# Blank rows issued from ScalarE's queue in attention, row copies moved within preparation, keys loaded ahead of queries

## The chip, the core and the metric

The kernel runs on one core of one Trainium2 chip. The metric is the device time of one execution in microseconds (us). A core has five engines with an instruction stream each: TensorE (PE; its weight loads are listed as PEld), VectorE (DVE), ScalarE (ACT), GpSimd (POOL) and SyncE (SP). They run side by side and meet only at semaphores. SP, ACT and POOL also issue DMA transfers; an engine that issues one is held for the time of the issue, and the transfer runs on by itself until it raises its semaphore.

## The reference, cut to what matters

Two transformer layers over 8 sequences of 512 tokens with 128 features; the change touches only the first layer. Its attention and its mixture of experts both read the normalised input:

```
xn = layernorm(x)
q, k, v = xn @ Wq.T + bq, xn @ Wk.T + bk, xn @ Wv.T + bv     # 16 heads of 8
o = softmax(q k^T / sqrt(128)) v ;  attn = o @ Wo.T + bo
xf = rmsnorm(xn) * ln_w
logits = xf @ Wg + bg ; two experts of 8 per token, softmax of their logits
y_e = (silu(xf @ W1a_e + b1a_e) * (xf @ W1b_e + b1b_e)) @ W2_e + b2_e
x = x + attn + sum over chosen experts of weight * y_e
```

The second layer (attention over heads, a quantised MLP) follows.

## The kernel before

The program is a row of stages. `prep` (preparation) and `attention` come first, then the experts together with the second layer. Each stage ends with a barrier of all engines, in which POOL also clears the stage's semaphores (L119).

**Preparation** goes through the 8 sequences ("images" here, c = 0 to 7), every engine with a loop of its own (`pipelined`, which writes the first and last steps out and loops over the rest). For image c DVE normalises one image ahead (`norm(c + 1)`: `xc` L347, `xnS` L355, `xfS` L363). PE transposes `xnS` and `xfS` of image c (L427), multiplies by the weights for q and k (L433), v (L437) and the router (L444). ACT copies the two transposes out of PSUM (`xnT` L267, `xfT` L271; these are the row copies), then adds the bias to q and k (`qk32`, L278). q and k are each split into three bf16 parts. Part 1 is a copy on ACT (L281). Its rest is taken on POOL for q (L324) and on DVE for k (L399). Part 2 is a copy of the rest on ACT (L284; q first, then k). Part 3 is the rest of the rest, on POOL for q (L327) and on DVE for k (L406). So within an image ACT runs: xnT, xfT, q32, q part 1, k32, k part 1, q part 2, k part 2; the next image's xnT comes after k part 2. POOL also makes the rms scales for several images at a time and `xf_tok` (L318), and DVE adds the bias to v (L393) and to the logits (L402). The tile `part` has two halves, used in turn; ACT waits for the parts of image c - 2 to be written (`s_scr`) before it writes into them again.

SP writes the parts of each image to DRAM (`qscr`, `kscr`; 4 transfers of 96 KB, L234), waiting for part 3 of q, then for part 3 of k. After image 1 it loads the keys of image 0 for attention (L179), after images 3 and 5 the two halves of the queries of image 0 (L174). At the end of each step it copies one eighth of the blank rows from DRAM to DRAM into `xs` (759 KB, L242): `xs` is the buffer in which attention later scatters token rows by expert, and the rows that no token takes must be blank. After the last step SP waits for all part writes and for all blank copies to land (L244 to L246). This is the end of preparation.

**Attention** takes each image in 16 steps (u = 0 to 15). A group g is four steps and four heads. In a step PE makes four score products (L933), four products from which DVE takes row maxima for the group two ahead (L913 and L718), and applies probabilities to values (L945). ACT makes the four exponentials (L642). At u % 4 == 1 ACT negates a group's maxima (L648), POOL splits them into three bf16 rows (L156, L593, L597), and SP loads these rows into `QZ` (`load_max`, three small transfers, L554), where the next group's scores need them. The products of maxima for the *next* image begin at u = 8 of an image (g = 2); there PE waits until all 18 loads of the next image's queries and keys have landed (`s_qk`).

In image b SP issues, in this order: the maxima rows for group 1, the 12 query loads of image b + 1, the maxima rows for group 2, the 6 key loads of image b + 1, and the maxima rows that follow. Before the first of these loads it waits until image b - 1 no longer uses the buffers (`s_sc`). From image 2 on POOL scatters token rows into `xs` (L610), after it has waited for the places to be known (`s_placed`).

## Time and profile before

| | |
|---|---|
| median of 3 runs | 1116.48 us (1114.50, 1116.48, 1122.83) |
| the profiled execution | 1114.24 us, of which the span of instructions is 1112.4 us |
| busy over the span | PE 86%, DVE 77%, ACT 63%, POOL 59% |
| preparation | 0 to 93.87 us of the span |
| attention's first images, from the first probabilities applied to values in one image to that in the next | 52.90 us (image 0), 51.63, 51.77, 52.33, 51.01, 51.20, 51.31 (image 6) |

The profile is one execution. Times in it are microseconds from the start of the span. A timeline row gives the start, the duration, the engine, the line of the kernel, the operation with output and inputs, and the count of instructions merged in the row; in brackets stands how long the engine had been idle before, and who ended that idle time. Rows of a DMA queue (SPq, ACTq) give the time that the issue took on that engine. The landing is not in them.

### The profile page before, as it was taken

The numbers are of one execution on the slowest core, as the hardware profiler recorded it, in microseconds if no ns is written. First come the engines' busy times: TensorE is split into PE (matmuls) and PEld (weight loads), VectorE is DVE, ScalarE is ACT, GpSimd is POOL, SyncE is SP. The second block draws the span as 40 slices with busy tenths as digits, with TensorE's granted clock in tenths as the row PEclk, the third lists the DMA queues.
The fourth block names the chain that finished last, engine by engine and source line by source line (L and its number), as shares of the span: only waits on it lengthen the run. The fifth ranks groups of instructions, "written<-read, shape, count | busy, mean of one in ns | idle before, by whom it ended". The sixth has DMA issues, their size and how long they took to land.

```text
span 1112.4 us, 16710 instructions
## 1 busy us (share of the span) xinstructions
PE 952.3 (86%) x4773; PEld 539.4 (48%) x4773; DVE 859.3 (77%) x1412; ACT 702.1 (63%) x1278; POOL 655.7 (59%) x619
## 2 busy tenths in 40 slices
PE   3675989999899999997599999989278999999994
PEld 2451223232333333332477767777146667776773
DVE  6575889988788888784577677777269999999992
ACT  4461666767676767676567767766156766767751
POOL 6751111144443334333457777776549999999894
PEclk9785899999999999999699999999679999999996
DMA  3673303040303132200534444432330111100000
GB/s 99 187 218 108 65 11 59 2 73 16 74 24 74 31 57 43 48 17 1 161 91 139 129 114 141 134 112 68 71 38 1 30 28 25 19 6 10 11 5 15
DMA packets 77802, 70.96 MB, mean 64 GB/s; under 512 B 14425, under 2 KB 68444, under 8 KB 76828
## 3 DMA queue, kind: packets, MB, share of 16 engines
q1 hardware_dynamic: 63324, 55.50, 19.6%
q0 software_dynamic: 12384, 14.04, 5.7%
q8 instruction: 35, 0.57, 0.2%
q10 hardware_dynamic: 2016, 0.50, 0.2%
q14 instruction: 43, 0.35, 0.1%
HBM read 50.86 MB, written 24.96 MB: 68 GB/s over the span
## 4 chain that ended last, share of the span: by engine, by line
POOL 19%; issue 14%; PE 7%; DMA 6%; DVE 2%; ACT 2%; SPq 0%; POOLq 0%; DVEq 0%; ACTq 0%
DMA ytok<-yt_e,dest_e 5%; POOL ytok L1152 5%; POOL pv L1478 4%; POOL hu L1496 2%; POOL w_lo_e L1146 2%; POOL prod L161 2%; PE ps L1293 2%; PE ps L1294 1%; PE ps L1295 1%; POOL xu L1459 1%; ACT w_hi_e L1175 1%; POOL rstd L1442 1%; POOL on L1489 1%; PE ps L1786 1%; POOL x_tok L1451 1%
## 5 line engine op out<-in xcount | busy, mean ns | idle before, releaser
L718 DVE TENSOR_REDUCE mx_a<-ps 128x1 f32<-128x512 f32 x512 | 323.5, 683 | 74.8 <-PE ps L913 73.0
L642 ACT ACTIVATE PR_a<-ps 128x512 f32<-128x512 f32 x512 | 272.3, 600 | 107.2 <-PE ps L933 99.9
L913 PE MATMUL ps<-KS,QZ 96*128 96x512 bf16 x512 | 202.6, 398 | 25.7 <-PEq L119 13.7
L933 PE MATMUL ps<-QZ,KS 99*128 99x512 bf16 x512 | 193.9, 384 | 11.1 <-ACT PR_a L642 9.4
L156 POOL TENSOR_TENSOR mrow_a<-nm_a,unit_col 16x128 bf16<-16x128 f32 x32 | 12.5, 389 | 252.7 <-ACT nm_a L648 252.7
L1478 POOL TENSOR_TENSOR pv<-ex,qkv 128x2048 f32<-128x2048 f32 x32 | 150.6, 4708 | 11.8 <-ACT ex L1709 11.7
L913 PEld LDWEIGHTS ps<-KS,QZ 96*128 96x128 bf16 x512 | 50.1, 98 | 187.8 <-DVE mx_a L718 136.7
L945 PE MATMUL ps<-PR_a,VA 128*32 128x512 f32 x1024 | 136.6, 605 | 0.7 <-ACT PR_a L642 0.7
L1146 POOL TENSOR_TENSOR w_lo_e<-raw_e,w_hi_e 128x512 fp32r<-128x512 f32 x69 | 88.7, 1301 | 62.3 <-ACT w_hi_e L1175 61.9
L1786 PE MATMUL ps<-prod,ident 128*128 128x256 f32 x512 | 114.2, 381 | 8.2 <-issue 7.5
L1152 POOL DMA_INDIRECT ytok<-yt_e,dest_e x92 | 94.9, 1032 | 31.5 <-issue 24.0
L1786 PEld LDWEIGHTS ps<-prod,ident 128*128 128x128 f32 x512 | 96.0, 190 | 24.2 <-issue 11.6
L1293 PE MATMUL ps<-x_hi_e,w_hi_e 128*128 128x512 f32 x184 | 79.4, 432 | 17.6 <-DVE h_e L1242 17.6
L1591 DVE TENSOR_REDUCE o<-pv 128x128 f32<-128x2048 f32 x32 | 72.2, 2258 | 12.7 <-POOL pv L1478 12.7
L933 PEld LDWEIGHTS ps<-QZ,KS 99*128 99x128 bf16 x512 | 49.8, 98 | 62.8 <-ACT PR_a L642 22.1
L1214 ACT CAST h_hi_e<-h_e 128x512 fp32r<-128x512 f32 x92 | 57.0, 620 | 36.1 <-DVE h_e L1242 36.1
L1242 DVE SCALAR_TENSOR_TENSOR h_e<-ps,bias_e,act_a_e 128x512 f32<-128x512 f32 x92 | 68.6, 745 | 12.2 <-ACT act_a_e L1193 11.6
L610 POOL DMA_INDIRECT xs<-xf_tok,place x64 | 62.7, 980 | 20.8 <-issue 16.2
L1279 DVE TENSOR_TENSOR h_lo_e<-h_e,h_hi_e 128x512 fp32r<-128x512 f32 x92 | 74.0, 805 | 0.1
L1294 PE MATMUL ps<-x_lo_e,w_hi_e 128*128 128x512 f32 x184 | 73.1, 398 | 0.0
L1295 PE MATMUL ps<-x_hi_e,w_lo_e 128*128 128x512 f32 x184 | 73.1, 397 | 0.0
L161 DVE TENSOR_TENSOR prod<-ps,qkv 128x1792 f32<-128x1792 f32 x32 | 63.2, 2014 | 5.3 <-ACT qkv L1688 5.2
(239 smaller groups left out, 1778.6 us busy)
## 6 DMA issues: line engine op xcount, KB each, us to landing
QZ<-qscr SPq DMA_DIRECT2D x96, 64.0 KB
xs<-in_blank SPq DMA_DIRECT2D x8, 759.0 KB, 6.6
xt_e<-xs SPq DMA_DIRECT2D x23, 264.0 KB, 3.7
raw_e<-in_W1a SPq DMA_DIRECT2D x23, 256.0 KB, 2.9
raw_e<-in_W1b SPq DMA_DIRECT2D x23, 256.0 KB, 3.4
raw_e<-in_W SPq DMA_DIRECT2D x23, 256.0 KB, 3.6
x_tok<-ytok POOLq DMA_DIRECT2D x14, 256.0 KB, 5.0
qscr<-part_p SPq DMA_DIRECT2D x16, 192.0 KB, 4.0
```

The lines of the kernel that those rows point to most:

```text
L161: return eng.tensor_tensor(dst.rearrange("p (d h g) -> p d h g", h=H, g=H)[:, d0:d1, :, :], q.rearrange("p (d h) -> p d h", h=H)[:, d0:d1, ...
L642: nc.scalar.activation(PR[:, u % 2, j, :], ps[:, pos % 3, :], ACT.Exp, scale=scale).then_inc(s_pr, 1)
L718: nc.vector.reduce_max(mx[:, g % 2, col:col + 1], ps[:, max_bank(g, u, i), :], AX.X).then_inc(s_mxr, 1)
L913: nc.tensor.matmul(ps[:, max_bank(g, u, i), :], q[:, qt * P:(qt + 1) * P], kk, start=True, stop=True).then_inc(s_mxp, 1)
L933: nc.tensor.matmul(ps[:, pos % 3, :], k[:, kt * P:(kt + 1) * P], q, start=True, stop=True).then_inc(s_sc, 1)
L945: last = nc.tensor.matmul(ps[32 * j:32 * j + 32, AVB, :], VA[:, p, kt * H + 4 * j + g, at:at + 32], PR[:, u % 2, j, :], start=(g % 2 == 0 ...
L1146: nc.gpsimd.tensor_tensor(w_lo[s % NB][:, n, :], raw[s % 2][:, n, :], w_hi[s % NB][:, n, :].bitcast(FP32), ALU.subtract).then_inc(s_wlo, 1)
L1152: nc.gpsimd.indirect_dma_start(out=ytok[:, :], out_offset=bass.IndirectOffsetOnAxis(ap=dest[:, s % 4, i:i + 1], axis=0), in_=yt[:, s % 2, ...
L1293: nc.tensor.matmul(out, hi, m_hi, start=start, stop=False)
L1294: nc.tensor.matmul(out, hi, m_lo, start=False, stop=False)
L1478: nc.gpsimd.tensor_tensor(pv[:, k, :].rearrange("p (h d g) -> p h d g", d=D, g=H), ex[:, j % 2, k, :].rearrange("p (h g) -> p h g", g=H).u ...
L1786: last = nc.tensor.matmul(ps[:, SC, k * HH:(k + 1) * HH], ident[:, :], prod[:, j % 2, k, d * HH:(d + 1) * HH], start=d == 0, stop=d == D - 1)
```

## The change

Four edits:

1. SP no longer issues the blank copies in preparation. ACT issues them in attention, four in image 0 and four in image 1, at u = 2, 6, 10 and 14, after the first two exponentials of the step. POOL waits for all eight before the first scatter, in image 2.
2. Preparation no longer waits for the part writes at its end. `part` and `s_scr` outlive the stage, and SP waits for the writes in attention, before it loads the keys of image 1.
3. In preparation ACT copies xnT and xfT of image c + 1 between the part-1 copies and the part-2 copies of image c (`rows_T`).
4. In attention SP loads the six key transfers of image b + 1 first, ahead of the maxima rows for group 1, and all twelve query transfers right behind these rows.

```diff
         def prep(v_all, xf_tok, lg, part, QZ, KS, VA, s_qk, s_scr):
...
-                part = t("part", [P, 2, 2, 3, T], BF16)
...
                         def step(c, p, turn, edge):
...
-                            part_rows = span(c, NS * CH // B)
-                            sp.dma_start(xs[part_rows, :], a["blank"][part_rows, :]).then_inc(s_cleared, 16)
                         pipelined(sp, B, 2, B, 0, step)
-                        for p in range(2):
-                            sp.wait_ge(s_scr[p], WRITES * B // 2)
-                        sp.wait_ge(s_cleared, 16 * B)
...
-                        def step(c, p, turn, edge):
-                            late = edge is None or edge >= 2
+                        def rows_T(c, p, late):
                             act.wait_ge(s_tn, c + 1)
                             if late:
                                 act.wait_ge(s_v, c - 1)
...
                             nc.scalar.mul(xfT[:, p, :], ps[:, 1, :], lnw[:, 0:1]).then_inc(s_xfT, 1)
+
+                        def step(c, p, turn, edge):
+                            late = edge is None or edge >= 2
                             if late:
                                 act.wait_ge(s_scr[p], turn() * WRITES)
...
                                 nc.scalar.copy(part[:, p, n, 0, :], qk32[:, p, n, :]).then_inc(s_1, 1)
+                            if edge is None or edge < B - 1:
+                                rows_T(c + 1, 1 - p, edge is None or edge >= 1)
                             for n, (s_r, s_2) in enumerate(((s_qr, s_q2), (s_kr, s_k2))):
                                 act.wait_ge(s_r, c + 1)
                                 nc.scalar.copy(part[:, p, n, 1, :], qkr[:, n, :]).then_inc(s_2, 1)
+                        rows_T(0, 0, False)
                         pipelined(act, B, 2, 2, 2, step)
...
         def attention(v_all, xf_tok, lg, QZ, KS, VA, s_qk, s_scr, scale):
...
                             for g in range(G):
                                 if edge == B - 1 and g == G - 1:
                                     break
+                                if g == 0 and edge != B - 1:
+                                    if edge == 0:
+                                        for half in range(2):
+                                            sp.wait_ge(s_scr[half], WRITES * B // 2)
+                                    if edge != 0:
+                                        sp.wait_ge(s_sc, b * 64)
+                                    load_qk(sp, QZ, KS, s_qk, b + 1, 1 - p, (1,))
                                 load_max(b * 4 + (g + 1), (g + 1) % 2, (g + 1) % 4, p if g < 3 else 1 - p)
-                                if g < 2 and edge != B - 1:
-                                    if g == 0 and edge == 0:
+                                if g == 0 and edge != B - 1:
+                                    if edge == 0:
                                         sp.wait_ge(s_zero, 1)
-                                    if g == 0 and edge != 0:
-                                        sp.wait_ge(s_sc, b * 64)
-                                    load_qk(sp, QZ, KS, s_qk, b + 1, 1 - p, (g,))
+                                    load_qk(sp, QZ, KS, s_qk, b + 1, 1 - p, (0,))
...
                                 if b == 2 and g == 0:
                                     pool.wait_ge(s_placed, 1)
+                                    pool.wait_ge(s_cleared, 16 * 8)
...
+                        def blank_rows(n):
+                            rows = span(n, NS * CH // 8)
+                            act.dma_start(xs[rows, :], a["blank"][rows, :]).then_inc(s_cleared, 16)
...
+                                if edge in (0, 1) and u % 4 == 2:
+                                    blank_rows(4 * edge + u // 4)
```

What this does to the order on the engines, at three places. First SP at the end of preparation, images 6 and 7: before,

```order
L234 DMA qscr<-part_p 64x3x512 x2
L234 DMA kscr<-part_p 64x3x512 x2
L242 DMA xs<-in_blank 16x12144
L234 DMA qscr<-part_p 64x3x512 x2
L234 DMA kscr<-part_p 64x3x512 x2
L242 DMA xs<-in_blank 16x12144
L222 UNCONDITIONAL_BRANCH
```

and with the change (the part writes of images 5, 6 and 7, with the query loads of image 0 between the first two):

```order
L231 DMA qscr<-part 64x3x512 x2
L231 DMA kscr<-part 64x3x512 x2
L175 DMA QZ<-qscr 8x8x512 x6
L231 DMA qscr<-part 64x3x512 x2
L231 DMA kscr<-part 64x3x512 x2
L231 DMA qscr<-part 64x3x512 x2
L231 DMA kscr<-part 64x3x512 x2
L219 UNCONDITIONAL_BRANCH
```

The blank copies are gone from between the writes and from behind the last one. Then ACT in preparation, images 0 and 1: before,

```order
L267 COPY xnT_p<-ps 128x512
L271 ACTIVATE xfT_p<-ps,lnw 128x512
L278 ACTIVATE qk_p<-ps,bqk_p 128x512
L281 CAST part_p<-qk_p 128x512
L278 ACTIVATE qk_p<-ps,bqk_p 128x512
L281 CAST part_p<-qk_p 128x512
L284 CAST part_p<-qkr_p 128x512 x2
L267 COPY xnT_p<-ps 128x512
L271 ACTIVATE xfT_p<-ps,lnw 128x512
```

and with the change:

```order
L258 COPY xnT_p<-ps 128x512
L262 ACTIVATE xfT_p<-ps,lnw 128x512
L272 ACTIVATE qk_p<-ps,bqk_p 128x512
L275 CAST part<-qk_p 128x512
L272 ACTIVATE qk_p<-ps,bqk_p 128x512
L275 CAST part<-qk_p 128x512
L258 COPY xnT_p<-ps 128x512
L262 ACTIVATE xfT_p<-ps,lnw 128x512
L280 CAST part<-qkr_p 128x512 x2
```

The next image's two row copies now stand ahead of this image's two part-2 copies. Last, SP in attention from the last weight load on, image 0: before,

```order
L564 DMA w_a<-in_w_down 128x352
L554 DMA QZ<-mrow_a 1x16x128 x3
L174 DMA QZ<-qscr 8x8x512 x12
L554 DMA QZ<-mrow_a 1x16x128 x3
L179 DMA KS<-kscr 24x4096
L179 DMA KS<-kscr 16x4096
L179 DMA KS<-kscr 8x4096
L179 DMA KS<-kscr 24x4096
L179 DMA KS<-kscr 16x4096
L179 DMA KS<-kscr 8x4096
L554 DMA QZ<-mrow_a 1x16x128 x9
```

and with the change:

```order
L561 DMA w_a<-in_w_down 128x352
L180 DMA KS<-kscr 24x4096
L180 DMA KS<-kscr 16x4096
L180 DMA KS<-kscr 8x4096
L180 DMA KS<-kscr 24x4096
L180 DMA KS<-kscr 16x4096
L180 DMA KS<-kscr 8x4096
L551 DMA QZ<-mrow_a 1x16x128 x3
L175 DMA QZ<-qscr 8x8x512 x12
L551 DMA QZ<-mrow_a 1x16x128 x9
```

The keys moved from behind the second set of maxima rows to ahead of the first, and the last load of a next image is now a query load, issued one group earlier than the last key load was.

## Rows read from the trace of the kernel before

**Rows 1.** Waits of the SP queue, 80 to 95 us (total us, times, longest)

```profile
SPq L246 <- DMA xs<-in_blank: 6.0, 1, 6.0
```

**Rows 2.** Timeline, end of preparation and start of attention

```profile
81.04 1.15 POOL L327 TENSOR_TENSOR part_p<-qkr_p,part_p 128x512 bf16<-128x512 f32 x1 [0.73 <-ACT part_p L284]
81.20 1.40 SPq L242 DMA_DIRECT2D xs<-in_blank  x1
81.72 1.02 DVE L406 TENSOR_TENSOR part_p<-qkr_p,part_p 128x512 bf16<-128x512 f32 x1 [0.58 <-ACT part_p L284]
82.64 1.26 SPq L234 DMA_DIRECT2D qscr<-part_p  x2
83.94 2.06 SPq L234 DMA_DIRECT2D kscr<-part_p  x2
86.05 0.81 SPq L242 DMA_DIRECT2D xs<-in_blank  x1
...
93.91 2.58 PE L913 MATMUL ps<-KS,QZ 96*128 96x512 bf16 x5 [13.72 <-PEq L119]
```

**Rows 3.** Blank copies on SP: issue ns (least/median/most), first and last start, time to landing

```profile
L242 SPq DMA_DIRECT2D xs<-in_blank x8: 558/642/1395, 27.9 to 86.1; - x8
...
DMA to landing us min/median/max: 4.9/6.6/7.9
```

**Rows 4.** Timeline, preparation, image 5's last copies to image 7's first

```profile
69.98 0.88 DVE L406 TENSOR_TENSOR part_p<-qkr_p,part_p 128x512 bf16<-128x512 f32 x1 [0.58 <-ACT part_p L284]
...
70.78 1.52 DVE L347 TENSOR_TENSOR xc_p<-x_tok,small_p 128x512 f32<-128x512 f32 x1
...
72.34 0.69 DVE L355 TENSOR_TENSOR xnS_p<-xc_p,small_p 128x512 f32<-128x512 f32 x1
...
73.07 0.69 DVE L363 TENSOR_TENSOR xfS_p<-xnS_p,small_p 128x512 f32<-128x512 f32 x1
...
73.68 0.68 DVE L393 TENSOR_TENSOR v_all<-ps,bv_p 128x512 f32<-128x512 f32 x1
...
74.31 1.02 DVE L399 TENSOR_TENSOR qkr_p<-qk_p,part_p 128x512 f32<-128x512 f32 x1
...
74.48 0.60 PE L427 MATMUL ps<-ident,xfS_p 128*128 128x128 f32 x4
74.82 1.17 ACT L284 CAST part_p<-qkr_p 128x512 bf16<-128x512 f32 x2 [0.54 <-POOL qkr_p L324]
...
76.37 0.69 ACT L271 ACTIVATE xfT_p<-ps,lnw 128x512 f32<-128x512 f32 x1
...
77.73 0.69 ACT L278 ACTIVATE qk_p<-ps,bqk_p 128x512 f32<-128x512 f32 x1 [0.68 <-issue]
```

**Rows 5.** Who waited for the key loads (L179): us, times

```profile
  PE ps L913: 9.9, 6
```

**Rows 6.** Timeline, u = 8 of attention's image 0

```profile
141.16 1.09 ACT L642 ACTIVATE PR_a<-ps 128x512 f32<-128x512 f32 x2
...
142.84 0.39 PE L913 MATMUL ps<-KS,QZ 96*128 96x512 bf16 x1 [1.69 <-DMA KS<-kscr]
...
143.37 1.89 DVE L718 TENSOR_REDUCE mx_a<-ps 128x1 f32<-128x512 f32 x3 [1.24 <-PE ps L913]
```

**Rows 7.** Timeline of the SP queue, attention's image 0

```profile
119.78 1.78 SPq L554 DMA_DIRECT2D QZ<-mrow_a  x3
121.60 9.23 SPq L174 DMA_DIRECT2D QZ<-qscr  x12
132.09 1.84 SPq L554 DMA_DIRECT2D QZ<-mrow_a  x3
133.98 2.38 SPq L179 DMA_DIRECT2D KS<-kscr  x6
```

**Rows 8.** Timeline of ACT, steps 2 and 3 of attention's image 0

```profile
125.59 2.07 ACT L642 ACTIVATE PR_a<-ps 128x512 f32<-128x512 f32 x4 [0.78 <-PE ps L933]
128.44 1.57 ACT L642 ACTIVATE PR_a<-ps 128x512 f32<-128x512 f32 x3 [0.78 <-PE ps L933]
```

More of the change, by code:

```diff
@@ L180, in load_qk, with prep @@
                             row += rows
-        def prep(v_all, xf_tok, lg, QZ, KS, VA, s_qk):
+        def prep(v_all, xf_tok, lg, part, QZ, KS, VA, s_qk, s_scr):
             with stage() as (st, sem):
@@ L218, in prep @@
                 s_q3, s_k3, s_vs, s_lgs = sem("q_part3"), sem("k_part3"), sem("v_stored"), sem("logits_stored")
-                s_scr = [sem(f"parts_written{p}") for p in range(2)]
-                WRITES = 16 * 4
                 with nc.Block() as block:
@@ L1832, in build @@
             s_qk = [v_stack.enter_context(nc.semaphore(f"qk_loaded{p}")) for p in range(2)]
+            s_scr = [v_stack.enter_context(nc.semaphore(f"parts_written{p}")) for p in range(2)]
             xf_tok = sb("xf_tok", [P, NT, XW], FP32, v_stack)
@@ L1835, in build @@
             lg = sb("lg", [P, NT, E], FP32, v_stack)
+            part = sb("part", [P, 2, 2, 3, T], BF16, v_stack)
             QZ = sb("QZ", [P, 2, 8, 2, T], BF16, v_stack)
@@ L1838, in build @@
             VA = sb("VA", [P, 2, TT * H, VW], FP32, v_stack)
-            prep(v_all, xf_tok, lg, QZ, KS, VA, s_qk)
-            attention(v_all, xf_tok, lg, QZ, KS, VA, s_qk, 1.0 / F ** 0.5)
+            prep(v_all, xf_tok, lg, part, QZ, KS, VA, s_qk, s_scr)
+            attention(v_all, xf_tok, lg, QZ, KS, VA, s_qk, s_scr, 1.0 / F ** 0.5)
         with stage() as (st, sem):
```

6 lines of the change are left out of this document (3 added, 3 removed).

## The prediction, made before the change was run

> **What bounds the kernel now.** I read the timeline of preparation first, then the waits of SP and of PE, then attention step by step. Two places in these stages stand still for a transfer.
>
> The first is the end of preparation. The last computation is DVE's part 3 of k, which ends at 81.72 + 1.02 = 82.74; POOL's part 3 of q ends at 82.19 [rows 2]. SP is still issuing a blank copy until 82.60. It then issues the last q writes until 83.90, the last k writes until 86.00 and the last blank copy until 86.86, and then waits 6.0 us for a blank copy to land [rows 1, 2]. PE's first product of attention starts at 93.91, after 13.72 us of idling [rows 2]. From the end of the wait (86.86 + 6.0 = 92.86) to that product is 1.05 us: barrier and semaphore clearing.
>
> The second is step u = 8 of an attention image, where PE may not start the next image's products before that image's 18 loads have landed. The keys were issued last. PE waited for them six times, 9.9 us in all [rows 5]. In image 0 the keys are issued until 133.98 + 2.38 = 136.36 and PE is let go at 142.84, after 1.69 us idle [rows 6, 7]. DVE lost 1.24 us there, because it still had earlier maxima to take. Outside these waits PE, DVE and ACT pace each other, and the change touches them little.
>
> **The change part by part.**
>
> *End of preparation.* With no wait for landings, the stage ends when SP has issued its last k write. Without the blank copy at 81.20, the two q writes start when q is ready, at 82.19, and take 1.26 [rows 2]: 83.45. The two k writes then take 1.26 if they are like the q writes, 2.06 as now, when they were queued behind more traffic: 84.7 to 85.5. I take the first, since that row's surroundings are nearer to a queue without blank copies. Plus 1.05: 85.8 instead of 93.9. **Gain 8.1, bounds 7.3 and 8.1.** The waits for part writes moved to SP in attention cost nothing: they stand ahead of key loads issued about 20 us later. In the order of the changed kernel nothing else is waited for at this barrier. Behind that wait on SP stand the maxima rows for group 1.
>
> *Row copies in preparation.* In the old order image 6's k part 2 waits for DVE: part 3 of k (0.88), xc (1.52), xnS (0.69), xfS (0.69), v (0.68), rest of k (1.02), from 69.98 to 75.33, then the copy ends at 75.99 [rows 4]. In the new order ACT may not reach part 2 before it has copied the next image's xfT. The chain is then part 3 of k, xc, xnS, xfS, then PE's transposes (0.60), xfT (0.69), part 2 of q and part 2 of k (1.17 together) [rows 4]. The first four are the same 3.78. What follows them was 0.68 + 1.02 + 0.6 = 2.3 and is 0.60 + 0.69 + 1.17 = 2.46: each image in such a chain gets about 0.2 longer, up to 0.45 when DVE's rest of k does not collide with POOL. There are three such images (4 to 6): a loss of 0.5 to 1.35. Before them, ACT and PE run ahead, but DVE's moments and POOL's scales of the later images set the time, and they begin as before. The last image gains. It has no next rows to copy, and its own are there already: ACT starts q32 at 77.73 now, and could do so right behind k part 2 at 75.99, 1.74 earlier [rows 4]. **Net gain 0.4** (1.74 less 1.35), bounds a loss of 1.0 and a gain of 2.0; the rest of the effect is not in rows of the old order.
>
> *Keys first.* Six of the seven waits add up to 9.9 [rows 5]. In the new order the keys of image 1 are issued as soon as the weight loads are out, before 119.78. The queries follow the maxima rows as they do now, until 121.60 + 9.23 = 130.83 [rows 6]. This is 5.5 us before the last key load was issued (136.36), and the wait to be cured is 1.69 [rows 6, 7]. A key load landed at most 142.84 - 136.36 = 6.5 us after the last issue. Even if the queries need that long, they are there at 137.3, and PE wants them at 142.84 - 1.69 = 141.15. For later images the keys are issued when the image before last lets the buffer go, earlier still. What is late next at u = 8? ACT's last exponential of the step ends at 141.16 + 1.09 = 142.25 [rows 7], under the wait for the loads; without the wait the step ends on it, so nearly all of PE's idle time comes back. If DVE sets the pace instead, 1.24 of the 1.69 comes back, 0.45 less. It has extra routing work in images 0 to 2, so up to 1.4 less. The seventh image is not among the six waits; it may have one like image 0's. **Gain 9.9, bounds 8.5 and 11.6.**
>
> *Blank copies on ACT.* Eight issues, one in each of eight steps with u % 4 == 2. Such an issue took SP 0.56 to 1.40 us, 0.64 in the middle [rows 3]. ACT has a gap of 0.78 in each of the steps shown, waiting for PE's scores [rows 8], and the issue stands between the second and the third exponential, ahead of that gap. So 0.64 is covered and 1.40 sticks out by 0.62: 0 to 5.0 for eight, and 0.64 × 8 = 5.1 if no gap covers it. I take 0.12 each, because the middle value fits the gap and only the slowest issues, seen while part writes shared SP's queue, do not. **Loss 1.0, bounds 0 and 5.1.** POOL's new wait before the scatters comes in image 2; the last blank copy is issued at u = 14 of image 1, and 7.9 us [rows 3] is under three steps, which ends about where POOL gets there. Behind that wait stand scatters and the next maxima rows.
>
> *Sum.* -8.1 - 0.4 - 9.9 + 1.0 = -17.4. Against the profiled execution's own time, 1114.24 (span 1112.4 and 1.84 around it), this gives 1096.8. The median of the runs is 2.2 us above that execution, which would make it 1099.1. I predict between the two: **1098**.
>
> A rule speaks against part of this. The row shows a blank copy landing 4.9 to 7.9 us after its issue from SP [rows 3]. The Trainium skill, page "DMA: Bandwidth & Descriptors", section "Issuing engines are not separate DMA queues", says that transfers issued from ScalarE, SyncE or GpSimd run on the same 16 DMA engines and interleave, so that another issuing engine saves only the issue time. By that rule the blank copies are not free in attention. They share the engines with the query loads and the maxima rows. By the rule images 0 and 1 would keep up to their two waits, at 1.69 each as in image 0, and the sum would be -14.0. No row here shows a blank copy beside attention's loads.
>
> **The rivals.**
>
> A. *The wait at u = 8 stays, now for the queries.* They land last, and in images 0 and 1 two blank copies run beside them. For: 7.9 us for a blank copy added to 137.3 is 145.2, past 141.15. Against: the queries are issued over 9.2 us and most are long landed by then; images 2 to 6 have no blank copies. Images 0 and 1 alone cost under 1.69 each: 1101. If all seven keep the wait, 9.9 is lost: 1108.
>
> B. *Nothing at the end of preparation but the wait.* The new order of copies could hold part 2 of q until xfT arrives in every image, so that preparation gets longer by more than I found, say 1 us for each of images 3 to 6. Against it: the first four links of the chain are the same, and the last image gains. The time would be 1098 + 4.4 = 1102.
>
> C. *Slower: ACT is held by a blank copy.* If the issue on ACT lasted until the data had moved, or if the maxima rows behind a blank copy came that much late, each of eight would cost 6.6 less the gap of 0.78: 5.8, 47 in all, against a gain of 18.4 from the rest: 1116.5 + 47 - 18.4 = 1145. It ends slower than before from 18.4 / 8 = 2.3 us per copy. For it: one queue, 759 KB each. Against it: on SP the next issue followed 0.6 to 1.4 us later [rows 2, 3], and the maxima rows of a group are issued before the group's blank copy and 11 us behind the last one (119.78, 132.09 [rows 6]).
>
> D. *The change does not do what it says:* the stage's end waits for the landings after all, because a barrier lets no transfer stay open. The part writes took SP's last 3.3 us; with their landing (6.0 as for the blank copy) the first term shrinks to about 2: 1104. Against: 1.05 us is all that lies between the end of the wait and the first product, and no instruction there waits on a transfer.
>
> **How the numbers follow.** My forecast (all three terms within their bounds) has 70 in 100; its own range is 1092 (gains 8.1, 2.0 and 11.6, no loss: -21.7 from the profiled execution's 1114.24) to 1107 (gains 7.3 and 8.5, losses 1.0 and 5.1: -9.7 from the median, 1116.48). A has 10, mostly between 1101 and 1108; B has 6 at 1102; D has 7 at 1104; C has 5, and 2 for things not seen. The whole range is the same, 1092 to 1107: it takes in B, D and the nearer half of A, and leaves out C, the far end of A and the things not seen, about 13. A measurement of this kernel can tell about 1%, 11 us, from no change: faster means under 1105.3. Most of the forecast, B, D and the nearer half of A lie there: 78 in 100. The far end of A and forecasts that lose every bound are within 1%: 17. C is slower: 5.
>
> **What would show it.** In the profile after, PE's first product of attention should start at 84 to 87; SP should show no wait for a blank copy. L913's wait for key loads should be gone, with none for queries above 0.5 us; the seven images should take 1 to 2 us less each. ACT's blank issues should last 0.5 to 1.4 us, with the same step lengths at u = 2, 6, 10 and 14 to within 0.3. k part 2 of image 6 should end near 76 to 77, and DVE's last part 3 at 81 to 83. I am wrong if the start of attention moves by under 6 us, if PE waits at u = 8 for the queries, or if those eight steps grow by more than 1 us.

## The result, and the profile after

| | before | changed |
|---|---|---|
| median of the runs, taken side by side | 1118.08 us (4 runs, 1114.50 to 1122.83) | 1105.40 us (4 runs, 1104.00 to 1107.01) |
| the profiled execution | 1114.24 us, span 1112.4 | 1105.27 us, span 1103.4 |
| PE's first product of attention | 93.91 [rows 2] | 89.00 |
| first probabilities applied to values, image 0 and image 7 | 118.05, 480.19 | 113.14, 469.76 |
| images 0 to 6, from those of one image to those of the next | 52.90, 51.63, 51.77, 52.33, 51.01, 51.20, 51.31 | 52.15, 51.94, 50.75, 50.46, 50.48, 50.46, 50.38 |

The changed kernel takes 0.9878 of the time before (95% interval 0.9842 to 0.9914), so it is 1.2% faster, by 0.9 to 1.6%. Preparation ends 4.9 us earlier, and attention up to image 7 takes 5.5 us less (10.4 together). What follows takes 633.6 instead of 632.2 us. No edit touches that part, and in the profiles of this study it lasted 630.5 (e4) to 634.8.

The timeline at the end of preparation, answering [rows 2]:

```profile
84.53 1.19 DVE L403 TENSOR_TENSOR part<-qkr_p,part 128x512 bf16<-128x512 f32 x1 [0.58 <-ACT part L280]
85.20 1.25 SPq L231 DMA_DIRECT2D qscr<-part  x2
86.50 1.27 SPq L231 DMA_DIRECT2D kscr<-part  x2
...
89.00 3.17 PE L922 MATMUL ps<-KS,QZ 96*128 96x512 bf16 x6 [6.57 <-PEq L120]
```

From the end of the last part 3 (84.53 + 1.19 = 85.72) to the first product it is 3.28 us; before, it was 93.91 - 82.74 = 11.17. So 7.9 us are gone from this stretch. (Each of these transfers moves 192 KB, not the 96 KB of the description of the kernel.) But the last part 3 itself comes 3.0 us later than before, and only 4.9 remain.

What SP waited for up to 95 us (total us, times, longest), answering [rows 1]; the two rows left out are the program's start and the end of a loop, and nothing waits for a blank copy any more:

```profile
SPq L231 <- POOL part L324: 48.4, 8, 19.3
...
SPq L120 <- PEq L120: 0.5, 1, 0.5
...
```

The timeline of preparation, image 5's part 3 of k to image 6's part 2, answering [rows 4]:

```profile
72.01 1.24 DVE L403 TENSOR_TENSOR part<-qkr_p,part 128x512 bf16<-128x512 f32 x1 [1.20 <-ACT part L280]
72.65 1.49 POOL L315 TENSOR_TENSOR xf_tok<-xnS_p,small_p 128x512 f32<-128x512 f32 x1
73.17 1.52 DVE L344 TENSOR_TENSOR xc_p<-x_tok,small_p 128x512 f32<-128x512 f32 x1
74.11 1.60 POOL L321 TENSOR_TENSOR qkr_p<-qk_p,part 128x512 f32<-128x512 f32 x1
74.73 1.52 DVE L352 TENSOR_TENSOR xnS_p<-xc_p,small_p 128x512 f32<-128x512 f32 x1
76.28 0.69 DVE L360 TENSOR_TENSOR xfS_p<-xnS_p,small_p 128x512 f32<-128x512 f32 x1
76.31 1.11 PE L424 MATMUL ps<-ident,xnS_p 128*128 128x128 f32 x4 [2.47 <-DVE xnS_p L352]
77.21 1.06 PE L424 MATMUL ps<-ident,xfS_p 128*128 128x128 f32 x4
78.31 0.69 ACT L262 ACTIVATE xfT_p<-ps,lnw 128x512 f32<-128x512 f32 x1 [0.27 <-PE ps L424]
78.90 1.13 ACT L280 CAST part<-qkr_p 128x512 bf16<-128x512 f32 x2
```

Three durations are not those of [rows 4]. `xnS` takes 1.52 instead of 0.69: POOL's rest of q (74.11 to 75.71) now lies beside it. In the new order q32 and q part 1 of the next image follow k part 2 at once, so this rest comes early. Part 3 of k takes 1.24 instead of 0.88, beside POOL's part 3 of q, which ends at 72.70. And PE does the transposes of `xfS` in 1.06 instead of 0.60: it had stood idle for 2.47 us, and its granted clock was 0.50 (the 1.2 GHz level) from 76.30 to 78.30, where the kernel before had 1.00 (73.90 to 75.20). Image 6's k part 2 ends at 80.03, 8.05 after image 5's; before, it was 6.04 (69.95 to 75.99).

What PE waited for in attention (total us, times, longest); the first fence is before (90 to 490 us, less the start), the second after (90 to 480):

```profile
PE ps L913 <- DMA KS<-kscr: 9.9, 6, 2.4
...
PE ps L913 <- DVE mx_a L718: 2.1, 3, 0.8
```

```profile
PE ps L942 <- ACT PR_a L645: 7.5, 13, 1.8
PE ps L922 <- DVE mx_a L727: 5.8, 9, 0.8
...
PE ps L942 <- DMA QZ<-mrow_a: 0.2, 1, 0.2
```

The 9.9 us for key loads are gone and nobody waits for a query load. But PE's waits for DVE's maxima grew from 2.1 to 5.8 us: at u = 8 a new wait has partly taken the old one's place. Here it is in image 3 (timeline):

```profile
291.77 0.69 DVE L727 TENSOR_REDUCE mx_a<-ps 128x1 f32<-128x512 f32 x1
...
292.52 0.39 PE L922 MATMUL ps<-KS,QZ 96*128 96x512 bf16 x1 [0.57 <-DVE mx_a L727]
```

PE's first product of the next image waits for DVE's last maximum of this one, since the kernel gives both products the same PSUM bank. The seven steps that end with the wait at u = 8 (start of the value products to the next start) took 4.82, 3.82, 4.95, 5.56, 4.24, 4.44 and 4.61 before, 32.4 in all. Now they take 3.90, 3.77, 3.82 and four times 3.70, 26.3 in all. The edit gave 6.2 us.

The blank copies on ACT (issue ns, least/median/most; time to landing), answering [rows 3], and one of them with SP's next maxima rows (timeline, image 1):

```profile
L672 ACTq DMA_DIRECT2D xs<-in_blank x8: 496/497/615, 115.9 to 207.0; - x8
...
DMA to landing us min/median/max: 4.4/4.8/5.9
```

```profile
179.86 0.50 ACTq L672 DMA_DIRECT2D xs<-in_blank  x1
180.62 4.66 SPq L551 DMA_DIRECT2D QZ<-mrow_a  x3
...
187.60 0.39 PE L942 MATMUL ps<-QZ,KS 99*128 99x512 bf16 x1 [0.18 <-DMA QZ<-mrow_a]
```

ACT is let go after half a microsecond. But SP, which issues right behind it, needs 4.66 us for three maxima rows that took 1.78 to 1.84 in [rows 7], and PE's scores just begin to wait for them. Three of the eight blank copies had such an issue behind them: one query load took 2.52 us at u = 2 of image 0, one maxima row 2.57 at u = 2 of image 1, and at u = 6 of image 1 two rows took 2.73 and 1.27. Behind the other five each row took 0.5 to 0.6. The eight steps with blank copies grew by little, about 0.5 us in all: 0.14 at u = 2 of image 0, and 0.34 at u = 6 of image 1 (4.08 against 3.74 in e8, below, where no blank copy lies there).

### The profile page after: what moved, and what is told of

The parts are those of the page before. It is cut to its first block, busy times and chain, and to the rows that moved or that the text cites. A ratio compares the mean times of both kernels' runs of the same rounds, so it can differ in the third digit from the quotient of the medians.

```text
span 1103.4 us, 16712 instructions
## 1 busy us (share of the span) xinstructions
PE 957.9 (87%) x4773; PEld 542.5 (49%) x4773; DVE 863.4 (78%) x1412; ACT 702.5 (64%) x1278; POOL 655.3 (59%) x619
## 4 chain that ended last, share of the span: by engine, by line
POOL 19%; issue 14%; PE 9%; DMA 6%; DVE 2%; ACT 2%; SPq 0%; POOLq 0%; DVEq 0%; ACTq 0%
DMA ytok<-yt_e,dest_e 5%; POOL ytok L1161 5%; POOL pv L1487 4%; POOL hu L1505 2%; PE ps L1302 2%; POOL w_lo_e L1155 2%; PE ps L1303 2%; PE ps L1304 2%; POOL prod L162 2%; POOL xu L1468 1%; ACT w_hi_e L1184 1%; POOL on L1498 1%; POOL rstd L1451 1%; POOL x_tok L1460 1%; PE ps L1795 1%
## 5 line engine op out<-in xcount | busy, mean ns | idle before, releaser
L922 PEld LDWEIGHTS ps<-KS,QZ 96*128 96x128 bf16 x512 | 50.1, 98 | 173.7 <-DVE mx_a L727 135.1
```

The costliest lines, as they stand in the source:

```text
L922: nc.tensor.matmul(ps[:, max_bank(g, u, i), :], q[:, qt * P:(qt + 1) * P], kk, start=True, stop=True).then_inc(s_mxp, 1)
```

## The experiments

A ratio is to the kernel before, run on the same chip beside it. Its medians there were 1116.03 (e1 to e4), 1115.34 (e5 to e8) and 1116.43 us (e9, e10).

### e1: the changed kernel with the old order of ACT's copies

```diff
-                        def rows_T(c, p, late):
+                        def step(c, p, turn, edge):
+                            late = edge is None or edge >= 2
                             act.wait_ge(s_tn, c + 1)
...
-
-                        def step(c, p, turn, edge):
-                            late = edge is None or edge >= 2
...
-                            if edge is None or edge < B - 1:
-                                rows_T(c + 1, 1 - p, edge is None or edge >= 1)
...
-                        rows_T(0, 0, False)
```

> The changed kernel with only the row copies put back where they were (behind the part-2 copies). Theory 1, that moving these copies lengthened preparation by about 3 us: DVE's last part 3 of k ends at 82 to 83 us instead of 85.7, attention's first product starts near 86 instead of 89.0, and the kernel is about 3 us faster than the changed one, near 1102 (14.5 to 16.5 us under before in the same call). Rival, that preparation got longer because the blank copies left SP's queue or because part outlives the stage: the last part 3 stays at 85 to 86 and the time at 1105.

Measured: 1103.35 us (1102.15 to 1105.12), ratio 0.9874 (0.9846 to 0.9902). The median is 2.05 us under that of the changed kernel, but the ratio is nearly the same (0.9878), so the time does not show the 3 us that were expected. The places on the timeline say more:

```profile
82.94 0.88 DVE L398 TENSOR_TENSOR part<-qkr_p,part 128x512 bf16<-128x512 f32 x1 [0.58 <-ACT part L276]
87.09 9.15 PE L917 MATMUL ps<-KS,QZ 96*128 96x512 bf16 x16 [5.37 <-PEq L120]
```

The last part 3 ends at 83.82 instead of 85.72 (82 to 83 was expected), and the first product comes 1.9 us earlier. In this profile image 6's `xnS`, at 71.03, takes 0.69 again. So the moved copies lengthen preparation. By how much differs between traces: with the old order the last part 3 ends between 82.51 and 83.82 in six kernels (before, e1, e3, e4, e6, e8), with the new order alone at 85.72 and 85.43 (e2). That is 1.6 to 3.2 us later, 2.4 between the means. In image 1 PE waited 0.92 for maxima rows behind a blank copy (0.18 in the changed kernel), so image 1 gave 0.8 of the 1.9 back (52.73 against 51.94).

### e2: only the copies moved, the rest as before

```diff
-                        def step(c, p, turn, edge):
-                            late = edge is None or edge >= 2
+                        def rows_T(c, p, late):
...
+                            if edge is None or edge < B - 1:
+                                rows_T(c + 1, 1 - p, edge is None or edge >= 1)
                             for n, (s_r, s_2) in enumerate(((s_qr, s_q2), (s_kr, s_k2))):
...
+                        rows_T(0, 0, False)
                         pipelined(act, B, 2, 2, 2, step)
```

> The kernel before with only the row copies moved ahead of the part-2 copies. Theory 1: DVE's last part 3 of k ends at 85 to 86.5 us instead of 82.7, attention starts at 96.5 to 97.5 instead of 93.9, and the time is 2 to 4 us above before. Rival, that the loss needs the other edits: the last part 3 stays at 82 to 83 and the time is that of before within 1 us. My prediction's working had a gain of 0.4 here.

Measured: 1117.82 us (10 runs, 1109.69 to 1122.52), ratio 1.0009 (0.9982 to 1.0037). The last part 3 ended at 84.23 + 1.20 = 85.43, 2.7 later than before. The first product came at 95.61, 1.7 later (96.5 to 97.5 was expected); the rest lay under the wait for the blank copy. A loss of 1.7 is inside the interval, so the time does not show it; the two places do. In attention this profile had one odd pair of steps (7.05 and 4.43 in image 3), which comes back below.

### e3: only the keys first

```diff
+                                if g == 0 and edge != B - 1:
+                                    if edge != 0:
+                                        sp.wait_ge(s_sc, b * 64)
+                                    load_qk(sp, QZ, KS, s_qk, b + 1, 1 - p, (1,))
                                 load_max(b * 4 + (g + 1), (g + 1) % 2, (g + 1) % 4, p if g < 3 else 1 - p)
-                                if g < 2 and edge != B - 1:
...
-                                    load_qk(sp, QZ, KS, s_qk, b + 1, 1 - p, (g,))
+                                    load_qk(sp, QZ, KS, s_qk, b + 1, 1 - p, (0,))
```

> The kernel before with only the order of the loads in attention changed (keys first). If the keys' part of the gain is what the steps from u = 7 to u = 8 show in the changed kernel (26.28 us for seven steps against 32.44), these steps are 3.7 us each where they were 3.8 to 5.6, no wait for the key loads is left, and the time falls by 6 us. As the prediction had it, it would fall by 9.9. Rival, that the blank copies in attention ate the rest: the steps of images 0 and 1 get shorter here than the 3.90 and 3.77 of the changed kernel, by more than 0.3 each.

Measured: 1109.78 us (1108.51 to 1111.29), ratio 0.9923 (0.9897 to 0.9949): 6.2 us off by the medians, 8.6 by the ratio, whose interval reaches from 5.7 to 11.5. The time alone thus cannot tell 6 us from the 9.9 of the forecast; the steps can. Its steps at u = 8 are those of the changed kernel, 3.91, 3.82, 3.82 and four times 3.70. So the blank copies did not eat the missing 3.7 us; in the steps without them the edit gives no more.

### e4: only the blank copies moved and the end of preparation freed; loads and copies in the old order

```diff
...
-                            sp.dma_start(xs[part_rows, :], a["blank"][part_rows, :]).then_inc(s_cleared, 16)
...
-                        for p in range(2):
-                            sp.wait_ge(s_scr[p], WRITES * B // 2)
-                        sp.wait_ge(s_cleared, 16 * B)
...
                                 load_max(b * 4 + (g + 1), (g + 1) % 2, (g + 1) % 4, p if g < 3 else 1 - p)
                                 if g < 2 and edge != B - 1:
                                     if g == 0 and edge == 0:
+                                        for half in range(2):
+                                            sp.wait_ge(s_scr[half], WRITES * B // 2)
                                         sp.wait_ge(s_zero, 1)
...
                                     load_qk(sp, QZ, KS, s_qk, b + 1, 1 - p, (g,))
...
+                                if edge in (0, 1) and u % 4 == 2:
+                                    blank_rows(4 * edge + u // 4)
...
```

> The kernel before with only the end of preparation changed: blank copies issued by ACT in attention, part writes awaited by SP in attention ahead of the first load of image 1; copies and loads in the order of before. The prediction has 8.1 less 1.0 for the blank copies: attention's first product at 85.5 to 86.5 instead of 93.9, and 7 to 8 us less time. With the old order of loads the blank copies run beside queries and keys that land last: if they delay them, PE's wait at u = 8 of images 0 and 1 grows from 1.7 and about 1 us to 3 us or more; if not, it stays.

Measured: 1117.9 us (10 runs, 1112.94 to 1123.05), ratio 1.0008 (0.9987 to 1.0029). No gain shows, though the first product of attention came at 86.32, 7.6 us earlier. The profiled execution (1112.94) is the fastest of the ten, so the profile may show less of the loss than the others had. The timeline shows where the gain went, u = 8 of image 0, answering [rows 6, 7]:

```profile
125.08 1.83 SPq L546 DMA_DIRECT2D QZ<-mrow_a  x3
125.21 0.50 ACTq L664 DMA_DIRECT2D xs<-in_blank  x1
126.95 4.39 SPq L180 DMA_DIRECT2D KS<-kscr  x6
...
137.52 0.61 PE L914 MATMUL ps<-KS,QZ 96*128 96x512 bf16 x1 [3.38 <-DMA KS<-kscr]
...
140.41 1.94 PE L946 MATMUL ps<-PR_a,VA 128*32 128x512 f32 x8
```

The six key loads now follow a blank copy. Their issue takes 4.39 us instead of 2.38, and PE is let go 137.52 - 131.34 = 6.2 us after the last issue, about as long as before (6.5). So the blank copy cost the loads two microseconds while they were issued. PE waits 3.38 instead of 1.69. During that pause and after it the granted clock is lower (columns: stretch, its length, busy us and instructions of PE, PEld, DVE, ACT and POOL, granted clock, DMA share, GB/s):

```profile
134.00:138.00 4.00, 0.62 (x3) 0.21 (x3) 1.12 (x3) 1.24 (x3) 0.00 (x0) 0.73 0.21 37
138.00:142.00 4.00, 4.00 (x15) 0.87 (x13) 2.08 (x3) 1.94 (x4) 1.50 (x4) 0.50 0.01 4
```

At 0.50, the 1.2 GHz level, eight value products take 1.94 us instead of 1.07. The two steps took 7.88 and 3.91 (4.82 and 2.85 before). Image 1 had 7.98 and 3.51, with a wait of 3.9 us where the kernel before had none (3.82). Images 0 and 1 together lasted 9.7 us longer than before and images 2 to 6 1.7 less, so that by image 7 the 7.6 gained at the start were used up: its first value products stand at 480.63, before at 480.19. So beside the old order of loads, with the blank copies at these places, this edit gains nothing; the keys-first order issues the keys before a blank copy is under way. Whether later places for the blank copies (as in e8) would have done as much for the old order was not run. The Trainium skill, "DMA: Bandwidth & Descriptors", section "Issuing engines are not separate DMA queues", says that transfers issued from several engines run on the same 16 DMA engines and interleave; the longer waits (3.38 and 3.9 us) agree with it, but the two microseconds were lost in the issue (4.39 us), and the landing took no longer.

### e5: the changed kernel with only xnT moved; xfT behind the part-2 copies

```diff
                             nc.scalar.copy(xnT[:, p, :], ps[:, 0, :]).then_inc(s_xnT, 1)
+
+                        def rows_F(c, p, late):
                             act.wait_ge(s_tf, c + 1)
...
                                 nc.scalar.copy(part[:, p, n, 1, :], qkr[:, n, :]).then_inc(s_2, 1)
+                            if edge is None or edge < B - 1:
+                                rows_F(c + 1, 1 - p, edge is None or edge >= 1)
                         rows_T(0, 0, False)
+                        rows_F(0, 0, False)
```

> The changed kernel with only the xnT copy ahead of the part-2 copies; xfT goes back behind them. It tells apart what in the moved copies lengthens preparation. If it is the wait for the second transposes (PE takes xnS and xfS one after the other, 1.96 us at the low clock, and part 2 waits for xfT), an image loses about 0.9 us of its 8.05 and DVE's last part 3 of k ends near 83, as with the old order, while xnS in DVE still takes 1.52. If it is that POOL's rest of q now runs against DVE's xnS (1.52 instead of 0.69), the last part 3 stays at 85 to 86, since this order keeps that meeting.

Measured: 1101.77 us (1099.8 to 1103.42), ratio 0.9869 (0.9832 to 0.9906). The last part 3 ends at 80.78 (near 83 was expected), 4.9 us ahead of the changed kernel and 2.0 ahead of before:

```profile
71.17 1.52 DVE L357 TENSOR_TENSOR xnS_p<-xc_p,small_p 128x512 f32<-128x512 f32 x1
...
79.73 1.05 DVE L408 TENSOR_TENSOR part<-qkr_p,part 128x512 bf16<-128x512 f32 x1 [0.58 <-ACT part L282]
84.05 6.16 PE L927 MATMUL ps<-KS,QZ 96*128 96x512 bf16 x11 [6.30 <-PEq L120]
```

`xnS` still collides and takes 1.52. What is gone is part 2's wait for the second transpose. Some of the gain is given back in attention: images 0 and 1 took 53.67 and 52.82 against 52.15 and 51.94, with steps of 5.95 and 4.26 around the end of image 0 (5.68 and 3.13). In image 1 it is the step at u = 1, 4.06 instead of 2.86, where an operation of DVE took 1.37 instead of 0.17 beside POOL (e10 has the same, 1.33). By the ratio (0.9878 for the changed kernel) the time does not show a gain.

### e6: e1, and another PSUM bank for the last product of maxima of an image

```diff
-                    return SM + (16 * ((g + 2) % 4) + 4 * u + i) % 3
+                    k = 16 * ((g + 2) % 4) + 4 * u + i
+                    return SM + (1 if k == 63 else k % 3)
...
-                                    pe.wait_ge(s_mxr, b * 64 + k - {0: 0, 1: 3, 2: 3}.get(k % 64, 2))
+                                    pe.wait_ge(s_mxr, b * 64 + k - {63: 1, 0: 3, 1: 1, 2: 3}.get(k % 64, 2))
```

> The changed kernel with the old order of copies, and with PE's last product of maxima of each image put into another PSUM bank, so that the next image's first one, at u = 8, need no longer wait for the last maximum to be taken. Theory: this wait is what stands at u = 8 once the loads are there (0.57 us idle in front of the first product, in the changed kernel, until DVE's last maximum ends). The step from u = 7 to u = 8 falls from 3.70 to about 3.2 in images 2 to 6, and the time by 2 to 3 us against the same kernel without it. Rival: ACT's copy of the output and its last two exponentials set the step, and it stays at 3.6 to 3.7.

Measured: 1099.91 us (1098.61 to 1100.66), ratio 0.9857 (0.9822 to 0.9891), under e1 by 3.4 by the medians and by 1.9 by the ratios. The step at u = 8 is 3.26 in images 1 and 3 to 6 and 3.31 in image 2 (3.70 in e1). Here is image 3:

```profile
290.28 0.39 PE L918 MATMUL ps<-KS,QZ 96*128 96x512 bf16 x1
...
290.70 2.48 DVE L723 TENSOR_REDUCE mx_a<-ps 128x1 f32<-128x512 f32 x4
```

No wait stands before PE's product. The shared bank held back 0.44 to 0.51 us an image. Over all seven images the gain is read from e8, below, which has the same bank: steps of 3.26 to 3.40, 23.1 in all against 26.3 in the changed kernel. In image 0 e6's profile had the longest wait behind a blank copy: SP's maxima rows took 5.07 us to issue, and PE waited for them 1.55:

```profile
124.30 0.50 ACTq L668 DMA_DIRECT2D xs<-in_blank  x1
125.18 5.07 SPq L547 DMA_DIRECT2D QZ<-mrow_a  x3
...
132.15 0.39 PE L938 MATMUL ps<-QZ,KS 99*128 99x512 bf16 x1 [1.55 <-DMA QZ<-mrow_a]
```

The clock was 0.64 from 132 to 136, and the steps there took 4.74 and 4.37 instead of 2.85 and 3.91.

### e7: the changed kernel with xf_tok made by ACT instead of POOL

```diff
...
+                            for i in range(TT):
+                                last = nc.scalar.mul(xf_tok[:, span(c * TT + i, 1), 0:F], xnS[:, p, i:i + 1, :],
+                                                     rms[:, span(c * TT + i, 1)])
+                            last.then_inc(s_rows, 1)
...
-                            nc.gpsimd.tensor_tensor(xf_tok[:, span(c, TT), 0:F], xnS[:, p, :, :],
-                                                    rms[:, span(c, TT)].unsqueeze(2).to_broadcast([P, TT, F]),
-                                                    ALU.mult).then_inc(s_rows, 1)
...
```

> The changed kernel with the scaled rows for the experts (xf_tok) made by ACT, in four pieces behind part 1 of k, instead of by POOL. ACT waits there for 2 to 3 us an image. If POOL's work against DVE's xc and xnS lengthens preparation, one of the two falls from 1.52 to 0.69 us, images 4 to 6 take about 0.8 us less each and DVE's last part 3 ends at 83 to 84. If the longer chain through xfT does it, the last part 3 stays at 85 to 86.

Measured: 1102.74 us (1100.87 to 1106.23), ratio 0.9892 (0.9852 to 0.9931).

```profile
67.89 0.68 DVE L345 TENSOR_TENSOR xc_p<-x_tok,small_p 128x512 f32<-128x512 f32 x1
68.02 1.56 POOL L323 TENSOR_TENSOR qkr_p<-qk_p,part 128x512 f32<-128x512 f32 x1 [0.60 <-ACT part L275]
68.61 1.52 DVE L353 TENSOR_TENSOR xnS_p<-xc_p,small_p 128x512 f32<-128x512 f32 x1
```

With no `xf_tok` on POOL beside it, `xc` takes 0.68 instead of 1.52, while `xnS`, still beside POOL's rest of q, takes 1.52. So a full meeting of these two engines on two-input operations costs 0.83 us here. The last part 3 ended at 79.26, 6.5 us earlier (83 to 84 was expected), and the first product came at 82.90. That is also 3.5 us ahead of the kernel before, whose `xc` already took 1.52: this edit removes an old cost together with the new one, and so does not tell how much of the loss in preparation comes from the meeting. In the profile the gain was 5.4 us by image 7. The ratio, 0.9892 against 0.9878, shows no gain in time.

### e8: e6 with the blank copies at u = 8, 10, 12 and 14

```diff
-                                if edge in (0, 1) and u % 4 == 2:
-                                    blank_rows(4 * edge + u // 4)
+                                if edge in (0, 1) and u in (8, 10, 12, 14):
+                                    blank_rows(4 * edge + (u - 8) // 2)
```

> The kernel with the other bank and the old order of copies, and with the blank copies at u = 8, 10, 12 and 14 instead of 2, 6, 10 and 14. In the changed kernel the maxima rows behind the blank copy at u = 6 of image 1 took 4.66 us to issue on SP, and the step from 6 to 7 was 4.08 instead of 3.74 (4.83 with the old order of copies). If the blank copies hold up SP's issues in that place, this step returns to 3.74 and the steps 2 to 3 to 2.84 and 3.28, and 1 to 1.5 us are gained against the kernel without this move. If they hold up the maxima rows wherever they stand, steps behind u = 10 and 14 grow instead and the time stays.

Measured: 1097.54 us (1096.86 to 1099.76), ratio 0.9841 (0.9805 to 0.9876), under e6 by 2.4 by the medians and by 1.8 by the ratios, with intervals that overlap. In the profile images 0 and 1 both take 51.5 (54.85 and 52.36 in e6), and images 2 to 6 take 49.9 to 50.1. PE's waits for maxima rows fell from 3.0 us in e6 to 0.2. The new places are not free: behind the blank copy at u = 10 a maxima row of SP was again held for 2.97 and 2.56 us, and that step took 3.60 and 3.67 instead of 3.29 and 3.28, as the second part of the expectation had it. What is gone is the long wait.

### e10: e5, e6's bank and e8's places together; e9: and xf_tok on ACT

No new edit: e10 joins the diffs of e5, e6 and e8 on the changed kernel, e9 adds that of e7.

> The changed kernel with three edits at once: only the xnT copy moved (xfT behind part 2), the other PSUM bank for the last product of maxima, and the blank copies at u = 8, 10, 12, 14. If their gains add: last part 3 of k near 81, attention's first product near 84, images 0 and 1 at 51.5 us and images 2 to 6 at 50.0 to 50.1, so 1095 to 1096. If the gain of preparation is given back later (as one odd wait in an image of attention gave back some of it in the run with only xnT moved), 1097 or more.

> The same with the scaled rows made by ACT instead of POOL as well. If the meeting of POOL's rows with DVE's xc still costs preparation once xfT is out of the chain, the last part 3 of k ends at 78 to 80 and attention starts at 81.5 to 83, so 1093 to 1095. If ACT's four extra pieces then stand in the chain (ACT no longer waits 2 to 3 us there), it ends at 80 to 81 as without them and the time is 1095 to 1096.

Measured: e10 1098.52 us (5 runs, 1096.8 to 1100.71), ratio 0.9833 (0.9811 to 0.9855); e9 1096.45 us (5 runs, 1093.04 to 1097.46), ratio 0.9806 (0.9781 to 0.9831). The intervals of both and of e8 overlap. For e10 the expectation's second case came true: its last part 3 ended at 81.34 and its first product came at 84.62, 2.1 before e8's, but images 0 and 1 took 53.66 and 52.39 (51.5 each in e8) and gave it back. e9 is the fastest kernel of the study by median and ratio, 8 to 9 us under the changed one, though not the 1093 to 1095 that was expected. Its last part 3 ends 8.8 us ahead of the changed kernel's:

```profile
75.72 1.23 DVE L409 TENSOR_TENSOR part<-qkr_p,part 128x512 bf16<-128x512 f32 x1 [1.42 <-ACT part L288]
80.58 9.15 PE L929 MATMUL ps<-KS,QZ 96*128 96x512 bf16 x16 [7.73 <-PEq L120]
```

Not all of this reaches the end. e9's first product comes 6.1 us before e8's, but its ratio is only 0.0035, 3.9 us, lower. By image 7 of its profile 3.8 us of the 6.1 are left: image 4 took 52.29 and image 5 51.21, against 50.0 in e8.

## Why the prediction was right and wrong

The forecast was 1098, inside a range of 1092 to 1107; the kernel took 1105.4. The direction held, and the gain was smaller than forecast: 9.0 us between the profiled executions, where the sum said 17.4, and 12.7 between the medians taken side by side. The forecast gave 78 in 100 to a time under 1105.3; the median lies just above it.

| term | forecast | measured, to image 7 |
|---|---|---|
| end of preparation | -8.1 | -7.9 |
| row copies | -0.4 | +3.0 (between these two profiles; 1.6 to 3.2 over all) |
| keys first | -9.9 | -6.2 |
| blank copies on ACT | +1.0 | about +0.6 (what is left of 10.4) |

Two of the four terms, row copies and keys first, came out beyond their own bounds (a loss of 1.0; 8.5). That the time is still inside the range is in part luck: its upper end had set 5.1 us aside for the blank copies, of which about 0.6 were used. The signs of being wrong say the same. Attention started 4.9 us earlier, under the 6 that the prediction had named, because preparation's row copies took 3.0 of the 7.9; the marks for the last part 3 (81 to 83) and for image 6's k part 2 (76 to 77) were missed, at 85.72 and 80.03; and of the seven images only two took 1 to 2 us less. No wait for queries and eight steps grown by 0.5 in all were as it had them.

**End of preparation: right.** The last k writes took 1.27, as taken from the q writes (1.26), and from their end to the first product it was 1.23 instead of 1.05. Rival D (the stage's end waits for landings anyway) fell with SP's list of waits. What the sum missed is that the term was not its own: e4 shows it giving back everything where the keys come late.

**Row copies: wrong in sign.** The step that failed is "The first four are the same 3.78." They took 72.01 to 76.97, 4.96 us, since `xnS` met POOL's rest of q. The next link failed too, PE's transposes at 0.60: from the end of `xfS` to the end of both sets it took 1.30, by an engine that had been idle. Together 1.9 us for image 6, where the image took 2.0 longer. Of the 1.2 in the first four links 0.83 are `xnS` and 0.36 part 3 of k beside POOL. The images up to 5 had lost another 2.0 by then, half of it in image 3. The durations were read from an order in which POOL and PE stood elsewhere. The last image did gain, 1.2 instead of 1.74. This is the mechanism of rival B, with 3.0 lost of the 4.0 priced there (its 4.4 holds the forecast gain of 0.4 as well). e1 shows the loss by undoing the edit. e5 shows that it hangs on part 2's wait for xfT: with xnT alone moved `xnS` still takes 1.52, and the last part 3 ends 1.7 to 3.0 us ahead of the old order's. How the 3.0 divide between the longer links and the longer chain itself was not separated. The prediction's "up to 0.45" for an image without the collision should also be about 0.5 by its own rows (0.16 and 0.33).

**Keys first: right mechanism, mis-sized.** The step that failed is "nearly all of PE's idle time comes back." The prediction asked what is late next and looked at ACT's exponentials. The answer was DVE's last maximum, through a PSUM bank. e6 shows that this bank held 0.44 to 0.51 us an image, and e8's seven steps that it held 3.2 of the 3.7 us that were missing; e3 shows that the blank copies held none of it. Image 1, the seventh, had no wait to give back (3.82 before, 3.77 after). The marks 119.78, 121.60 and 132.09, cited from [rows 6], stand in [rows 7], and 141.16 the other way about; the sums are not touched by it. Rival A (the wait stays, for the queries) fell: no wait for a query load is left.

**Blank copies: right in sum, for a reason that was only half right.** The gap of ACT [rows 8] covered the issue of 0.5 us, as supposed. The price lay elsewhere, in SP's issues right behind a blank copy (4.66 us for three maxima rows). This is a small form of rival C's second condition, maxima rows that come late; its first, ACT held until the data had moved, fell at 0.50 to 0.62 us of issue. "The maxima rows of a group are issued before the group's blank copy" was false at two places of image 1, where the first row came 0.08 us (u = 2) and 0.76 us (u = 6) after it; elsewhere only one or two of the three rows were issued before it. In the changed kernel PE's slack covered nearly all of the delay, in e1 and e6 it did not.

**Blank copies beside the loads.** The rule of the Trainium skill that the prediction weighed would have kept a wait in images 0 and 1. In the changed kernel no such wait exists; without the keys-first edit (e4) it was 3.38 us in image 0, with a lower clock behind it. So the rule named the right danger, and the order of the loads removed it.

## What to carry to other kernels

A duration taken from a trace holds for the neighbours that it had there: before a chain of moved steps is added up, look at what each of the other engines will be doing beside each link. When a wait is removed, the next one may stand on a buffer (here a PSUM bank) that no row shows yet, so read which buffers the two sides share. Move a large transfer out of an idle stage only after the latency-critical small loads have been moved ahead of it, and count what is issued right behind it, on every queue.

## What the runs showed of the hardware that was not expected

**Operations of DVE beside POOL's.** The two engines do not meet at semaphores only. Beside POOL's 1.5 to 1.6 us operations DVE's 0.69 became 1.52, and its end lies where POOL's end plus one whole operation would put it: POOL's rest of q ends at 75.71, plus 0.69 is 76.40, and `xnS` ended at 76.25; for `xc` it is 74.14 plus 0.69, 74.83, and 74.69. The Trainium skill, "SBUF — State Buffer", section "SBUF: two separate sides", says that the port pair these two engines share is locked for a whole instruction and the other waits. The rows agree to within 0.15 us. In all of the collisions looked at DVE ended 0.54 to 0.55 us after POOL, whatever the overlap; part 3 of k (73.25 against 72.70) is another. One-input operations are not exempt: in e5 and e10 such an operation of DVE took 1.37 and 1.33 us beside POOL instead of 0.17.

**A large copy on ACT's queue and SP's issues.** In the nine profiles with the blank copies on ACT, an issue of SP that began up to 1.25 us after the start of ACT's issue took 0.50 to 0.83 us in 113 of 114 cases. Of the 27 that began 1.3 to 2.2 us after it, 26 took 1.96 to 3.23 us, and these ended 3.9 to 4.7 us after ACT's start. So what a blank copy costs hangs on what SP issues in that stretch. Why the issue is held there is not shown.

**A pause of PE is paid twice, sometimes.** In e4 (3.38 us), e6 (1.55) and e2 (2.56, then a granted clock of 0.50) the clock fell to or toward 1.2 GHz in the pause or after it, and at 0.50 the products took half as long again and more. Pauses of 1.69 and 2.44 us in the kernel before were followed by 1.00. At the end of image 0 all twelve profiles have the same pause of 1.81 us behind ACT's copy of the counts. In nine of them, the changed kernel among them, the clock stayed at 1.00; in e3, e5 and e10 it fell. PE was busy for about as long in both kinds (columns as above; the first fence is the changed kernel, the second e5):

```profile
158.99:162.99 4.00, 2.19 (x14) 0.58 (x13) 1.98 (x3) 2.76 (x5) 0.00 (x0) 1.00 0.86 152
162.99:166.99 4.00, 3.99 (x25) 1.26 (x22) 2.75 (x5) 3.25 (x7) 0.81 (x3) 1.00 0.26 49
```

```profile
154.16:158.16 4.00, 2.20 (x10) 0.62 (x13) 1.98 (x3) 2.76 (x5) 0.00 (x0) 0.85 0.83 154
158.16:162.16 4.00, 4.00 (x21) 1.06 (x17) 2.02 (x4) 2.55 (x6) 0.00 (x0) 0.72 0.25 47
```

So the same pause costs between 0 and about 1.4 us, and an edit that gains time elsewhere can lose some of it here. What decides it stays open.

**An odd stop of ACT.** In e9's image 4 ACT stood for 3.41 us although its scores had been made:

```profile
353.09 0.38 PE L949 MATMUL ps<-QZ,KS 99*128 99x512 bf16 x1
...
355.49 1.09 ACT L652 ACTIVATE PR_a<-ps 128x512 f32<-128x512 f32 x2 [3.41 <-PE ps L961]
```

e7 has a like one in image 4 (2.9 us). Both stops lie in the step u = 15, and no edit of either kernel stands there. In both, an 8 KB transfer of the queue q14 began 0.4 us into the stop, and ACT went on 1.8 or 1.9 us after its end; many other such transfers had no stop beside them. Whether ACT waited for it is not shown, and the cause stays open.
